# The end of the image in a four-way scan network: branch factors spread by TensorE, projection beside the branches, unrolled norms, folded expert sum

**Profiler page.** The page is one execution under the profiler, slowest core; times in us unless marked ns, Lnnn a source line. Parts: engine busy times, 40 slices in busy tenths (PEclk is TensorE's granted clock), DMA queues, the critical chain, the costliest instruction groups (busy, mean ns, idle before and its releaser), DMA issues.

```text
span 11039.6 us, 221033 instructions
## 1 busy us (share of the span) xinstructions
PE 8862.6 (80%) x65516; PEld 5736.8 (52%) x65516; DVE 8686.5 (79%) x17933; ACT 5266.6 (48%) x12458; POOL 1477.1 (13%) x2514
## 2 busy tenths in 40 slices
PE   6888688877888778887788877888778887788877
PEld 4555355543555535554355543555435554355543
DVE  7888588885888858888588885888858888588885
ACT  5555355543555435554355543555435554355543
POOL 1110111102111021110211102111021110211102
PEclk9878888888888788888887878888888888887878
DMA  0000100000000000000000000000000001000000
GB/s 21 2 2 11 41 5 2 2 32 23 2 2 2 29 26 3 2 2 32 23 2 2 2 30 24 3 2 2 33 23 2 2 2 34 22 2 2 2 32 23
DMA packets 60577, 140.82 MB, mean 13 GB/s; under 512 B 10712, under 2 KB 32992, under 8 KB 58080
## 3 DMA queue, kind: packets, MB, share of 16 engines
q1 hardware_dynamic: 59232, 124.53, 3.3%
HBM read 106.67 MB, written 17.83 MB: 11 GB/s over the span
## 4 chain that ended last, share of the span: by engine, by line
PE 53%; issue 22%; DVE 16%; ACT 6%; DVEq 1%; ACTq 1%; POOL 0%; SPq 0%; DMA 0%; POOLq 0%
PE px L469 7%; PE px L542 6%; PE pz L589 4%; PE pd L493 4%; PE pd L497 4%; DVE arena L1095 3%; PE pt L510 3%; PE pt L508 3%; PE pyy L576 3%; PE px L449 2%; DVE mix L1167 2%; PE px L565 2%; PE pd L730 2%; PE px L730 2%; PE pyy L581 2%
## 5 line engine op out<-in xcount | busy, mean ns | idle before, releaser
L1095 DVE SCALAR_TENSOR_TENSOR arena<-pre,conv_w,arena 128x256 f32<-128x256 f32 x4752 | 2211.9, 506 | 44.2 <-ACT arena L802 35.0
L381 POOL TENSOR_TENSOR arena<-state,ec 128x128 f32<-128x128 f32 x1024 | 527.3, 520 | 7124.7 <-DVE state L1173 7124.7
L1167 DVE SCALAR_TENSOR_TENSOR mix<-ebuf,gm 128x1024 f32<-128x1024 f32 x1024 | 1246.7, 1217 | 20.4 <-ACT ebuf L850 12.9
L469 PE MATMUL px<-ust,w_in 128*128 128x256 f32 x3216 | 1136.2, 472 | 20.4 <-DVE cum L1084 20.4
L497 PEld LDWEIGHTS pd<-cum,sel 96*128 96x128 bf16 x8256 | 786.5, 116 | 543.7 <-issue 321.7
L850 ACT ACTIVATE ebuf<-pd 128x1024 f32<-128x1024 f32 x1032 | 1051.1, 1019 | 35.9 <-DVE mix L1167 35.9
L493 PE MATMUL pd<-minus,cum 128*128 128x512 bf16 x2064 | 975.3, 473 | 54.5 <-issue 54.5
L845 ACT ACTIVATE btok<-pt 128x64 f32<-128x64 f32 x1032 | 231.4, 224 | 1563.8 <-PE pt L510 1563.4
L497 PE MATMUL pd<-cum,sel 96*128 96x128 bf16 x8256 | 970.6, 250 | 0.0
L519 PE MATMUL pz<-cum,sel_rows 96*128 96x256 bf16 x1040 | 229.8, 307 | 784.6 <-DVE zg L1213 784.6
L542 PE MATMUL px<-y,w_out 128*128 128x256 f32 x2048 | 858.9, 561 | 0.0
(11 more groups left out here) (230 smaller groups left out, 17059.3 us busy)
## 6 DMA issues: line engine op xcount, KB each, us to landing
mix<-factor_dram SPq DMA_DIRECT2D x128, 512.0 KB, 3.8
arena<-in_x SPq DMA_DIRECT2D x9, 2048.0 KB, 7.7
zg<-in_x SPq DMA_DIRECT2D x64, 256.0 KB, 2.8
out<-br SPq DMA_DIRECT2D x128, 128.0 KB, 1.7
power_dram<-power SPq DMA_DIRECT2D x512, 1.0 KB
w_in<-in_w_in SPq DMA_DIRECT2D x1, 1296.0 KB
w_out<-in_w_out SPq DMA_DIRECT2D x4, 128.0 KB
expert_w<-in_expert_w SPq DMA_DIRECT2D x1, 512.0 KB
```

The costliest lines, as they stand in the source:

```text
L469: ins = mm(px[:, t * UT:(t + 1) * UT], w_in[:, i, DIN + t * P:DIN + (t + 1) * P], ust[p][i][:], start=True, stop=True, skip_group_check=True)
L1095: ins = v.scalar_tensor_tensor(o, pre[k % 2][:, t, r:r + UT], conv_w[:, i, t, r:r + 1], o, ALU.mult, ALU.add)
L1167: v.scalar_tensor_tensor(mix[j][:], ebuf[:], 1.0, gm[j][:].unsqueeze(1).broadcast_to([P, NH, P]), ALU.min, ALU.mult).then_inc(mix_ready, 1)
```

**Old kernel.**

| what | number |
|---|---|
| median of 3 runs | 11066.91 us (11048.21 to 11113.78) |
| profiled execution | 11041.45 us, span 11039.6 us |
| busy share of the span | PE 80%, DVE 79%, ACT 48%, POOL 13% |
| chain that ended last | PE 53%, issue 22%, DVE 16%, ACT 6% |
| local convolution on VectorE, second image | from 2418.77 us |
| products with the factors | 2443.61 to 2486.82 us |
| weights of the branches (se) | to 2491.07 us |
| first fuse operation | 2496.68 us |
| group norm's statistics begin | 2536.08 us |
| sum x1 done, first norm begins | 2550.24 us |
| k and v; q; second norm begins | 2584.95; 2601.93; 2611.83 us |
| gates; experts begin | 2651.83; 2667.40 us |
| projection of one tile on TensorE | 1.02 + 3.60 us |

**Task.**

```python
# for each of 8 images x: 128 channels x 64 x 64 (L = 4096 tokens)
xp = x + pos_emb @ pos_proj_w
local = gelu(depthwise_conv3x3(xp, local_w))
for i in range(4):                      # rows, columns, rows in turn, columns in turn
    u = xp tokens in order PERMS[i]
    y = scan(u) * silu(z)               # the long part: a state-space scan over 4096 tokens
    y = y * rsqrt(mean(y * y, -1) + 1e-5) * norm_w     # one factor for each token
    branch[i] = (y @ W_out) back in the order of the image
stacked = [local, *branch]
wts   = sigmoid(gelu(stacked.mean(channels and tokens) @ se_w1 + b1) @ se_w2 + b2)
fused = sum(stacked * wts)
proj  = gelu(groupnorm(concat(stacked) @ proj_w.T) * gamma + beta)
x1 = x + fused + proj
t = x1 + attention(layernorm(x1))       # q * sum over tokens of k * v
out = t + experts(layernorm(t))         # 8 experts for each token, two of them weighted by softmax
```

**Patch.** The factors are no longer broadcast from DRAM. Sums of squares are stored in the order of the image (columns as single elements), loaded as 96 rows of 512 (three copies of 32), and after logarithm and exponential each factor is split into three bf16 parts, one in each copy. A bf16 matmul with one column of `sel` broadcast to 128 columns adds the three parts and spreads a row over the partitions into one of four PSUM banks, from which VectorE multiplies a tile of one branch. The scan's buffers `carried` to `decay` become slices of one buffer `wide`, which takes the projection at the end of the image; three tiles are projected between the spreading matmuls and five after the sums. Three fuse tiles move between the group norm's steps. The norms' loops over logarithm and exponential are unrolled, and the last addition of the experts' sum moves from a TensorE accumulation to VectorE.

```diff
-        carried = sb("carried", [P, 2, UT])
-        inside = sb("inside", [P, 2, UT])
-        y4 = [sb(f"y4{i}", [P, 2, UT]) for i in range(2)]
-        squares = sb("squares", [P, 2, UT])
-        decay = [sb(f"decay{i}", [P, 2, UT]) for i in range(2)]
+        wide = sb("wide", [P, L])
+        carried, inside, *y4, squares, decay0, decay1 = (
+            wide[:, i * 2 * UT:(i + 1) * 2 * UT].rearrange("c (t n) -> c t n", t=2) for i in range(7))
+        decay = [decay0, decay1]
...
-        powers, factors = gm[0], gm[1]
-        factor_rows = [m[:].rearrange("c e n -> c (e n)") for m in mix]
+        powers, remainder = (mix[0][0:96, i * 4:(i + 1) * 4, :].rearrange("c e n -> c (e n)") for i in range(2))
+        factors = sb("factors", [96, TT], BF16)
         power_dram = nc.dram_tensor("power_dram", [NBR, L], F32).ap()
-        factor_dram = nc.dram_tensor("factor_dram", [NBR, L], F32).ap()
...
+        def factor_bank(r):
+
+            return (pz[:], pt[:], py, pyt)[r % 4]
...
-                        sp.dma_start(power_dram[i, bass.ds(g * UT, UT)].rearrange("(q t) -> q t", q=4),
-                                     power[i % 2][0:P:32, :]).then_inc(power_stored[i % 2], 16)
+                        stored = (power_dram[i, bass.ds(g * UT, UT)].rearrange("(q t) -> q t", q=4) if i % 2 == 0 else
+                                  power_dram[i].rearrange("(r s) -> s r", s=HW)[bass.ds(g * ROWS, ROWS), :])
+                        sp.dma_start(stored, power[i % 2][0:P:32, :],
+                                     allow_slow_non_contiguous=(i % 2 == 1)).then_inc(power_stored[i % 2], 16)
                 for parity in range(2):
                     sp.wait_ge(power_stored[parity], HEAD + (b + 1) * (NG * NBR * 8))
-                sp.dma_start(powers[:], power_dram.rearrange("i (p t) -> (i p) t", t=P)).then_inc(powers_in, 16)
-                sp.wait_ge(factors_ready, b + 1)
-                sp.dma_start(factor_dram.rearrange("i (p t) -> (i p) t", t=P), factors[:]).then_inc(factors_stored, 16)
-                sp.wait_ge(factors_stored, (b + 1) * 16)
-                for r in range(4 * NBR):
-                    if r > 1:
-                        sp.wait_ge(branch_normed, HEAD + b * (4 * NBR) + r - 1)
-                    i, q = r // 4, r % 4
-                    sp.dma_start(factor_rows[r % 2], factor_dram[i:i + 1, q * L // 4:(q + 1) * L // 4]
-                                 .broadcast_to([P, L // 4])).then_inc(factor_in[r % 2], 16)
+                for part in range(3):
+                    sp.dma_start(powers[part * 32:(part + 1) * 32, :],
+                                 power_dram.rearrange("i (p t) -> (i p) t", t=TT)).then_inc(powers_in, 16)
                 with sp.Fori(0, NT // 2) as tp:
                     for h in range(2):
                         t = tp * 2 + h
-                        sp.wait_ge(se_ready, b + 1)
+                        sp.wait_ge(y4_ready, HEAD + (b + 1) * (NG * NBR))
                         sp.wait_ge(fused_ready, HEAD + b * NT + t - 1)
                         sp.dma_start(ks[h], tokens_of("x", b, t * TT, TT)).then_inc(x_tile_in[h], 16)
...
-                            mm(px[q * 32:(q + 1) * 32, 0:HW], ones[:, 0:32], squares[:, t, q * HW:(q + 1) * HW],
+                            row = squares[:, t, q * HW:(q + 1) * HW]
+                            mm(px[q * 32:(q + 1) * 32, 0:HW], ones[:, 0:32], row[:, ::-1] if i >= 2 and q % 2 else row,
...
-                pe.wait_ge(sums_act, (b + 1) * (1 + LOCAL_PE))
+                def spread_factors(t):
+                    for i in range(NBR):
+                        r = t * NBR + i
+                        if r >= 4:
+                            pe.wait_ge(branch_normed, HEAD + b * (NBR * NT) + r - 3)
+                        mm(factor_bank(r), sel[:, i * NT + t:i * NT + t + 1].broadcast_to([96, P]), factors[:],
+                           start=True, stop=True).then_inc(factors_mm, 1)
+
+                def project_tile(t):
+                    pe.wait_ge(branch_normed, HEAD + b * (NBR * NT) + t * NBR + NBR)
+                    pe.wait_ge(proj_copied, HEAD + b * NT + t - 1)
+                    h = t % 2
+                    for j in range(5):
+                        ins = mm(px[:, h * TT:(h + 1) * TT], proj_w[:, j, :], brf[(j + 4) % 5][:, t * TT:(t + 1) * TT],
+                                 start=(j == 0), stop=(j == 4))
+                    ins.then_inc(proj_mm, 1)
+
+                pe.wait_ge(factors_split, b + 1)
+                pe.wait_ge(btok_ready, HEAD + (b + 1) * AHEAD)
+                pe.wait_ge(y_taken, HEAD + units)
+                spread_factors(0)
+                spread_factors(1)
+                for t in range(2, NT):
+                    spread_factors(t)
+                    if t == 2:
+                        pe.wait_ge(sums_act, (b + 1) * (1 + LOCAL_PE))
+                    if t % 2 == 0:
+                        project_tile(t // 2 - 1)
                 pe.wait_ge(sums_dve, b + 1)
                 mm(pt[:, 0:5], ones[:], sums[:, 0:5], start=True, stop=False, skip_group_check=True)
                 for q in range(LOCAL_PE):
                     ins = mm(pt[:, 0:1], ones[:], sums[:, 5 + q:6 + q], start=False, stop=(q == LOCAL_PE - 1),
                              skip_group_check=True)
                 ins.then_inc(desc_mm, 1)
-                with pe.Fori(0, NT // 2) as tp:
-                    for h in range(2):
-                        t = tp * 2 + h
-                        pe.wait_ge(proj_copied, HEAD + b * NT + t - 1)
-                        for j in range(5):
-                            src = brf[(j + 4) % 5][:, bass.ds(t * TT, TT)]
-                            ins = mm(px[:, h * TT:(h + 1) * TT], proj_w[:, j, :], src, start=(j == 0), stop=(j == 4))
-                        ins.then_inc(proj_mm, 1)
+                for t in range(NT // 2 - 1, NT):
+                    project_tile(t)
...
-                    for half in range(2):
-                        ins = mm(o, quarter_sum[h][:, half, :], ident[:], start=False, stop=(half == 1))
-                    ins.then_inc(comb_mm, 1)
+                    mm(o, quarter_sum[h][:, 0, :], ident[:], start=False, stop=True).then_inc(comb_mm, 1)
...
+                def copy_projected(t):
+                    h = t % 2
+                    act.wait_ge(proj_mm, HEAD + b * NT + t + 1)
+                    af(wide[:, t * TT:(t + 1) * TT], px[:, h * TT:(h + 1) * TT], ACT.Copy).then_inc(proj_copied, 1)
+
+                for t in range(NT // 2 - 1):
+                    copy_projected(t)
...
-                with act.Fori(0, NT // 2) as tp:
-                    for h in range(2):
-                        t = tp * 2 + h
-                        act.wait_ge(proj_mm, HEAD + b * NT + t + 1)
-                        act.wait_ge(fused_ready, HEAD + b * NT + t + 1)
-                        af(tile(brf[1], t), px[:, h * TT:(h + 1) * TT], ACT.Copy).then_inc(proj_copied, 1)
                 act.wait_ge(affine_ready, b + 1)
                 for q in range(4):
                     s = slice(q * L // 4, (q + 1) * L // 4)
-                    af(brf[1][:, s], brf[1][:, s], ACT.Gelu_apprx_tanh, bias=gst[:, 12:13], scale=gst[:, 11:12]).then_inc(gelu_ready, 1)
+                    af(wide[:, s], wide[:, s], ACT.Gelu_apprx_tanh, bias=gst[:, 12:13], scale=gst[:, 11:12]).then_inc(gelu_ready, 1)
...
-                    with act.Fori(0, NT // 2) as tp:
-                        for h in range(2):
-                            t = tp * 2 + h
-                            e = (b * 2 + pass_) * NT + t
-                            act.wait_ge(var_mm, HEAD + e + 1)
-                            af(tile(brf[2], t), (pt, pyt)[h][:], ACT.Ln, bias=eps[:, 0:1]).then_inc(ln_ready, 1)
-                    with act.Fori(0, NT // 2) as tp:
-                        for h in range(2):
-                            t = tp * 2 + h
-                            e = (b * 2 + pass_) * NT + t
-                            act.wait_ge(ln_ready, HEAD + e + 1)
-                            af(tile(brf[2], t), tile(brf[2], t), ACT.Exp, scale=-0.5).then_inc(rstd_ready, 1)
+                    for t in range(NT):
+                        e = (b * 2 + pass_) * NT + t
+                        act.wait_ge(var_mm, HEAD + e + 1)
+                        af(tile(brf[2], t), (pt, pyt)[t % 2][:], ACT.Ln, bias=eps[:, 0:1]).then_inc(ln_ready, 1)
+                    for t in range(NT):
+                        e = (b * 2 + pass_) * NT + t
+                        act.wait_ge(ln_ready, HEAD + e + 1)
+                        af(tile(brf[2], t), tile(brf[2], t), ACT.Exp, scale=-0.5).then_inc(rstd_ready, 1)
...
+                def split_factors():
+                    dve.wait_ge(factors_ready, b + 1)
+                    v.tensor_copy(factors[:], powers).then_inc(split_step, 1)
+                    dve.wait_ge(split_step, b * 5 + 1)
+                    v.tensor_tensor(remainder, powers, factors[:], ALU.subtract).then_inc(split_step, 1)
```

(96 more changed lines are left out.)

**Effect.** Change in run time: -2.3%.

The changed kernel takes 10835.08 us (median of 4, 10811.41 to 10881.92) against 11084.68 us of the kernel before beside it, 250 us less by the medians. The ratio is 0.9767, 95% interval 0.9738 to 0.9796, which makes it about 258 us, or 32 us an image. The forecast was 10,660 us; the time lies outside its range.

The account below looks back on a forecast made before the run. In the end stage one engine at a time was taken as busy, so removals there count, eight times over. Savings of 13, 14, 18 and 6 us made 51 us an image, 408 in all: 10,660 us, between 10,560 and 10,790.

Parts of the forecast that it names:

- the products with the factors: End of each image: contiguous VectorE products against PSUM replace broadcast transfers, 43.2 to 27 us; net 13 us saved after splitting.
- splitting the factors: End of each image, on VectorE: splitting adds about 3.4 us, already counted in the products' net 13 us.
- weights to first norm: Fusing at the image's end: 10.5 us of projection waits vanish, filling group norm waits saves some 4 more; net 14 us.
- the norms: Logarithm and exponential loops: unrolling leaves two of eight 1.28 us table loads a pass; 9 us a pass, 18 an image.
- VectorE has room for its added sum: Experts: halving TensorE's two folds (0.64 us) saves about 0.2 us on each of 32 steps, 6 us an image.
- The strongest way to end slower: Scan: element-by-element stores of column powers, if 35 us each against 32.5 us per pair of units, give about 11,300 us.

**Why the prediction was wrong.**

The forecast took 51 us an image off the end of each of eight images, 408 us in all, to 10,660 us; measured were 10,835 us, 250 us off by the medians and 258 us by the ratio. The direction held, and so in the main did the reasons ahead of the experts. One term had the wrong sign.

**What made the kernel faster.** From the local convolution to the experts an image took 250.4 us before and 206.2 us after. By term, in the second image: the products with the factors fell from 43.2 to 28.8 us while splitting the factors added 3.1 us, a net 11.3 us (forecast 13); weights to first norm fell from 59.2 to 43.1 us, 16.1 us (forecast 14); the norms 9.2 and 5.2 us (forecast 9 each). Branch weights, k and v, q and the gates together gave 3.5 us that were not forecast. Together 45 us in that image, and the same sum was forecast for these terms. That the sums meet is partly luck: the forecast terms gave 42 us, the rest was not foreseen. TensorE's granted clock over this stretch also rose from 0.77 to 0.86, which the forecast did not count; no run separates its share. Only the norms' unrolling was undone by itself: with the loops put back the kernel took 10,956 us, 121 us more between medians. The other terms are read from the timeline alone.

**The term that failed: "VectorE has room for its added sum", 6 us gained.** The forecast halved TensorE's two folds (0.64 us a step), which came true (0.42 us after), and put VectorE's new sum at nothing because VectorE had room. By busy time that looks right; weighing, halving and finishing of a step before (groups by form, VectorE, 2350 to 2830 us: busy us, mean ns):

```profile
L1410 DVE TENSOR_TENSOR mix<-pd,ebuf 128x1024 f32<-128x1024 f32 x16 | 19.6, 1224 | 14.8 <-PE pd L730 14.8
...
L1416 DVE TENSOR_TENSOR inside<-y 128x256 f32<-128x256 f32 x32 | 14.3, 448 | 1.2 <-POOL y L426 1.0
...
L1422 DVE TENSOR_TENSOR br<-br,pz 128x128 f32 x14 | 3.9, 280 | 0.0
```

That is 1.95 us of a step of 2.77 us, and a sum of 128 columns at 0.28 us would have fitted. In the changed kernel that sum took 1.24 us, VectorE became the engine that sets the pace at 3.0 us a step, and the experts' stretch grew from 96.9 to 105.3 us: 8.4 us lost in place of 6 gained, 14.4 us an image or 115 us in all. This is the main part of the gain that is missing (408 us forecast, 250 to 258 measured); the range allowed for half of the experts' gain being lost, not for a loss. With only that addition given back to TensorE the kernel took 10,749 us and the stretch 96.5 us.

**Why the addition took 1.24 us.** It has both inputs in SBUF and starts 0.2 us after GpSimd's half sum has started; it ends 0.16 us after that half sum ends. When GpSimd's half sum was cut to 283 ns, the untouched addition took 292 ns. When the same sum was made by a reduction, which has one input, it took 0.42 us beside the full half sum, and the kernel took 10,700 us (ratio 0.9650, 0.9590 to 0.9710), 386 us less than the kernel before beside it and within 6% of the 408 us that were forecast; its experts' stretch of 92.8 us is 4.1 us below that of before, where 6 were forecast. A sum that is slow by itself, because it follows directly on the one that feeds it, is ruled out by both runs. That any VectorE operation is slow beside GpSimd is ruled out by the reduction, and by the sum of 128 columns with one input in PSUM that took 0.28 us inside the same half sum.

The Trainium skill says on its page "SBUF — State Buffer", section "Who interferes with whom", that a VectorE instruction with two SBUF inputs contends with a GpSimd instruction that reads SBUF, that the port pair which the two engines share is an exclusive lock, that issue order decides who blocks, and that `tensor_reduce` on trn2 never contends. The trace agrees: 1.24 us for the sum with two inputs, issued second, and 0.42 us for the reduction, in the same place of the same loop.

The profile before held a hint. The larger addition of the same loop, also with two inputs in SBUF, has a median of 415 ns there and a maximum of 883 ns. Three of its instances in the timeline of the kernel before, with the GpSimd operation beside each:

```profile
2672.12 0.62 POOL L343 TENSOR_TENSOR xp<-arena,pos  x1
2672.37 0.65 DVE L1416 TENSOR_TENSOR inside<-y 128x256 f32<-128x256 f32 x1
...
2674.20 0.68 POOL L349 TENSOR_TENSOR xp<-xp,pos 128x256 f32 x1
2674.27 0.88 DVE L1416 TENSOR_TENSOR inside<-y 128x256 f32<-128x256 f32 x1
...
2677.38 0.41 DVE L1416 TENSOR_TENSOR inside<-y 128x256 f32<-128x256 f32 x1
2677.62 1.29 POOL L426 TENSOR_TENSOR y<-mix 128x512 f32<-128x512 f32 x1 [0.77 <-DVE mix L1410]
```

Begun inside a GpSimd operation it took 0.65 and 0.88 us and ended after it; begun just ahead of one it took 0.41 us, and that is its usual place. GpSimd worked on other buffers in the first two (`xp`, `arena` and `pos` against `inside` and `y`), so a shared buffer is not what holds it up. A second addition directly behind it had to begin inside the half sum.

**The second norm.** The forecast took 9 us off each of the two norms, for table loads that the unrolling removes. That held in the first norm (34.7 to 25.5 us) but not in the second (40.0 to 34.8 us). There the 64 small router matmuls start with the first normed tile, before and after:

```profile
2638.04 13.76 PE L713 MATMUL pz<-router,br 128*128 128x8 f32 x64 [4.66 <-DVE br L1339]
...
2604.44 13.51 PE L726 MATMUL pz<-router,br 128*128 128x8 f32 x64 [3.56 <-DVE br L1369]
```

The first line is of the kernel before, the second of the changed one. Before, the exponentials with their loads ran until 2645.04, beneath these matmuls. What lay beneath other work was counted as if it stood alone.

**The strongest way to end slower** in the forecast was that the column branches' sums of squares, stored element by element, would hold the queue above 33 us a pair of units. Nothing like it shows: at the same granted clock a scan takes the same time, before and after, and two of the variants, with the same stores, have scans of 1,028.7 and 1,030.2 us on average against 1,027.9 us before. Two stretches, each from one image's first step sizes to its local convolution (columns: us, then busy us of PE, PEld, DVE, ACT, POOL, granted clock, DMA share, GB/s), first the kernel before:

```profile
2767.29:3804.09 1036.80, 872.38 (x7502) 603.20 (x7502) 889.72 (x1930) 563.28 (x1409) 118.37 (x241) 0.83 0.01 2
```

and the kernel after:

```profile
2739.68:3774.17 1034.49, 872.77 (x7502) 603.95 (x7502) 889.08 (x1929) 562.55 (x1409) 117.55 (x241) 0.83 0.01 2
```

**What stays open.** By the stages the change is worth 36 us an image (44.2 less 8.4), 286 us; the times show 250 to 258 us. The profile after has scans of 1,024 to 1,055 us (mean 1,039.5), the one before 1,004 to 1,041 us (mean 1,027.9), and the four variants means of 1,028.7 to 1,036.6 us; number of matmuls and VectorE's busy time are the same, and the granted clock goes from 0.86 in the shortest scan to 0.80 in the longest. That a shorter end of the image lowers the clock of the next scan does not show: the two variants whose ends were 5 and 9 us shorter than the changed kernel's (the addition on TensorE, the reduction) had scans of 1,030.2 and 1,028.7 us, and the one with the half sum cut, 12 us shorter, of 1,036.6 us. Why the scans scatter, these profiles don't settle, and no run was made for it.

**What to carry to other kernels.**

An operation's duration is a price only for the place where it was measured: before moving a sum to VectorE, look at what GpSimd does at that moment, and if both read SBUF, give the sum one SBUF input (a reduction, or an operand in PSUM) or put it ahead of GpSimd's operation. Room in an engine's busy share is worth nothing if the new work has to wait inside another engine's instruction. And count what a removed wait uncovers: a stage that ran partly beneath another gives back only the part that stood alone.

**What the hardware showed that was not expected.**

A VectorE sum of 128x128 float32 with both inputs in SBUF took 291 ns with GpSimd idle (the program's last step) and a median of 1236 ns when it started inside a GpSimd sum of 1.29 us; the profile counts the blocked time as busy, not as idle, so neither the waits nor the idle columns name GpSimd. The reduction with its single input (422 to 427 ns) and a sum of 128 columns with one input in PSUM (0.28 us) kept their time inside the same GpSimd sum; the weighing of 1024 columns, with one input in PSUM, kept its 1.22 us beside GpSimd's other operations.

GpSimd is held up in its turn. Its operation that begins while the VectorE sum still runs took a median of 662 ns in the changed kernel and 717 ns with the half sum cut, where it is 612 ns with the sum back on TensorE and 611 ns with the reduction.
